# Where the low halves of the mixer's state are made: VectorE or GpSimd

## The edit

The function `state_lo` moves from VectorE's program to GpSimd's, with the same wait, operands and semaphore. On VectorE it was piece 10 (first half of the channels) and piece 15 (second half) of an iteration. On GpSimd both halves of batch `q // 2 - 1` stand at the head of every even quad `q`, before that quad's row scatters and result stores.

```diff
+            def state_lo(b, c):
+                pool.wait_ge(s_yh, 2 * b + c + 1)
+                nc.gpsimd.tensor_tensor(out=chl[:, 1, c, :], in0=vpad[:, c, PAD:PAD + T],
+                                        in1=chl[:, 0, c, :].bitcast(F32), op=ALU.subtract
+                                        ).then_inc(s_yl, 1)
...
             for q in range(QUADS):
+                if q % 2 == 0 and 0 <= q // 2 - 1 < B:
+                    for c in range(CB):
+                        state_lo(q // 2 - 1, c)
                 s = next((s for s in range(1, NSTAGES) if done < B0[s + 1] * S * TOPK), None)
...
-            def state_lo(b, c):
-                dve.wait_ge(s_yh, 2 * b + c + 1)
-                V.tensor_tensor(out=chl[:, 1, c, :], in0=vpad[:, c, PAD:PAD + T],
-                                in1=chl[:, 0, c, :].bitcast(F32), op=ALU.subtract
-                                ).then_inc(s_yl, 1)
...
-                elif n == 10 and is_batch(b):
-                    state_lo(b, 0)
...
-                elif n == 15 and is_batch(b):
-                    state_lo(b, 1)
```

## What the kernel has to compute

```python
# mixer (per batch), v and g have 256 channels
u = xn @ in_w + in_b
g, v = split(u, 2)
v = causal_dwconv(v) + (scan(decay, v) @ mix_w + mix_b)
s = res + (sigmoid(g) * v) @ out_w + out_b
# experts (per token, its top 2 of 8)
h = silu(x @ Wg[e]) * (x @ Wu[e])
out = sum(weight[e] * (h @ Wd[e]))
```

## Where the time went without the edit

| what | value |
|---|---|
| time, median of 3 runs | 670.86 us (670.62 to 671.73) |
| the profiled execution: its time | 671.33 us |
| its span in the profile | 669.6 us |
| TensorE busy | 590.1 us (88%) |
| VectorE busy | 517.2 us (77%) |
| ScalarE busy | 400.7 us (60%) |
| GpSimd busy | 392.1 us (59%) |
| chain that ended last | PE 69%, DVE 15%, issue 7%, ACT 4% |

### Profiler output for the unedited kernel

How to read it: one execution, slowest core, us unless ns; L and a number is a source line. 1 busy time by engine, 2 the same in 40 slices (tenths; PEclk the granted TensorE clock), 3 DMA queues, 4 the chain that set the end, 5 groups by cost and what they waited for, 6 DMA issues and landing times.

```text
span 669.6 us, 14552 instructions
## 1 busy us (share of the span) xinstructions
PE 590.1 (88%) x3608; PEld 511.1 (76%) x3609; DVE 517.2 (77%) x1132; ACT 400.7 (60%) x893; POOL 392.1 (59%) x356
## 2 busy tenths in 40 slices
PE   2666699897989999999999999999999999999940
PEld 1566578686868788888888888888888878787940
DVE  6886767778797978788887869788787878988513
ACT  4485566465564657576666667575766667564631
POOL 4177556777674757786455657533343345758643
PEclk9999999898999999999999999999999999999985
DMA  8991222121211211221111112111111422546463
GB/s 200 330 249 49 63 57 59 57 73 58 58 57 41 59 49 47 82 65 48 52 48 44 51 49 57 48 40 32 40 32 38 163 65 82 174 138 190 134 195 112
DMA packets 68399, 58.34 MB, mean 87 GB/s; under 512 B 10272, under 2 KB 59552, under 8 KB 68352
## 3 DMA queue, kind: packets, MB, share of 16 engines
q1 hardware_dynamic: 59200, 38.64, 21.1%
q0 software_dynamic: 9152, 19.13, 8.8%
HBM read 33.48 MB, written 24.26 MB: 86 GB/s over the span
## 4 chain that ended last, share of the span: by engine, by line
PE 69%; DVE 15%; issue 7%; ACT 4%; DMA 1%; SPq 1%; POOL 1%; POOLq 0%; DVEq 0%; ACTq 0%
PE bank L1556 15%; PE bank L1378 12%; PE bank L1380 12%; PE bank L1379 12%; PE bank L1546 7%; PE bank L1485 4%; DVE acc_gates L1209 4%; PE bank L1395 2%; DVE work L1352 2%; PE bank L1387 2%; PE bank L1515 2%; DVE vpad L1216 2%; DVE chl L1239 1%; DMA xn<-in_L_attn_x_dram 1%; ACT xn L655 1%
## 5 line engine op out<-in xcount | busy, mean ns | idle before, releaser
L601 POOL DMA_INDIRECT y_tok<-work,to_row x142 | 167.5, 1180 | 160.7 <-ACT work L798 138.0
L562 POOL DMA_INDIRECT sorted_x<-xn,rows x128 | 135.6, 1059 | 58.8 <-issue 52.2
L1209 DVE SCALAR_TENSOR_TENSOR acc_gates<-vpad,params,acc_gates 128x512 f32<-128x512 f32 (+1 forms) x192 | 156.9, 817 | 2.6 <-issue 0.4
L1556 PE MATMUL bank<-dn_w,hid_t 128*128 x1136 | 151.0, 276 | 0.9 <-ACT work L798 0.7
L1556 PEld LDWEIGHTS bank<-dn_w,hid_t 128*128 128x128 f32 x1136 | 138.8, 193 | 1.4 <-issue 1.3
L1378 PE MATMUL bank<-gu_w,xhl 128*128 x284 | 127.3, 448 | 5.6 <-DVE work L1352 2.4
L829 ACT ACTIVATE hid_t<-bank 128x512 f32<-128x512 f32 x142 | 84.6, 596 | 74.0 <-PE bank L1546 73.4
L1352 DVE TENSOR_TENSOR work<-work,bank 128x512 f32<-128x512 f32 x142 | 97.2, 684 | 27.6 <-PE bank L1380 16.0
L1380 PE MATMUL bank<-gu_w,xhl 128*128 x284 | 113.3, 399 | 0.0
L1379 PE MATMUL bank<-gu_w,xhl 128*128 x284 | 112.6, 396 | 0.0
L1290 DVE TENSOR_TENSOR xhl<-bank,xhl 128x128 fp32r<-128x128 f32 x142 | 40.7, 287 | 72.9 <-ACT xhl L789 72.3
(11 more groups left out here) (166 smaller groups left out, 907.7 us busy)
## 6 DMA issues: line engine op xcount, KB each, us to landing
work<-sorted_x SPq DMA_DIRECT2D x142, 66.5 KB, 1.9
y<-y_tok SPq DMA_DIRECT2D x12, 512.0 KB, 4.9
xn<-in_L_attn_x_dram SPq DMA_DIRECT2D x8, 512.0 KB, 7.1
y<-in_L_attn_x_dram SPq DMA_DIRECT2D x16, 256.0 KB, 3.2
out_dram<-y SPq DMA_DIRECT2D x16, 256.0 KB, 2.2
y_tok<-work,to_row POOLq DMA_INDIRECT x142
gu_w<-in_L_ffn_Wg_dram SPq DMA_DIRECT2D x8, 256.0 KB, 6.9
gu_w<-in_L_ffn_Wu_dram SPq DMA_DIRECT2D x8, 256.0 KB, 6.5
```

What stands on the lines that cost most here:

```text
L562: pool.indirect_dma_start(sorted_x[part_of(b)], bass.IndirectOffsetOnAxis(ap=rows[:, k, t:t + 1], axis=0), records[:, t, :], None).then_in ...
L601: pool.indirect_dma_start(y_tok[0 if t < PT0[1] else 1], bass.IndirectOffsetOnAxis(ap=to_row[:, t:t + 1], axis=0), y_ring[:, t % RING * D: ...
L1209: V.scalar_tensor_tensor(out=a, in0=vpad[:, c, k:k + T], scalar=dww_c[:, c * K + k:c * K + k + 1], in1=a, op0=ALU.mult, op1=ALU.add).then_ ...
L1556: last = mm(banks[YP][:, 0:D], hid_t[:, par, n * P:(n + 1) * P], dn_w[:, bass.ds(w + n * D, D)], start=(n == 0), stop=(n == HB - 1))
```

## Timing with the edit

Change in run time: +6.2%.

The changed kernel took 712.64 us (median of 6 runs, 710.27 to 714.09) against 671.08 us before (median of 6 runs, the three of the table among them): a ratio of 1.0616, 95% interval 1.0594 to 1.0639. That is 41.6 us slower. The profiled execution spans 709.8 us instead of 669.6 us.

The account below looks back on a forecast made before the run. TensorE was taken as busy without a break mid-run, with GpSimd late at three places. Stalls of 25 us, less 4 us and another 1 us or so, gave net about +20 us: 691 us, range 682 to 698.

Parts of the forecast that it names:

- At three places GpSimd is behind: At the first, fifteenth and sixteenth batch, TensorE's mix product was to wait for GpSimd's late pair; stalls sum to 25 us.
- the middle of the run unharmed: Mid-run, TensorE busy without a break: GpSimd ahead, the mix product does not wait, the subtractions taken from VectorE return nothing.
- The three stalls that were named: Mix product waits for GpSimd's pair: first batch about 11 us, fifteenth about 7 us, sixteenth about 7.5 us.
- What VectorE's lighter load gives back: 4 us from vanished product waits for VectorE and its work near the end; another 1 us or so in early iterations.

## Looking back

### Why the prediction was wrong

The direction was right, and so was the mechanism, a late place in GpSimd's queue; the list of late places was short by two, and the size came out at half: 20 us slower were forecast, 41.6 us were measured.

**The main cause.** GpSimd works through its queue in order. In five of sixteen iterations the pair, the two subtractions of a batch, stood behind other work there, so that TensorE's mix product waited for it: 42.0 us in five waits in the changed kernel's trace. With only these five pairs on GpSimd and the other eleven on VectorE the kernel took 712.23 us, the full loss; with these five and one neighbour back on VectorE it took 668.45 us, no loss. With VectorE doing every subtraction, but waiting until GpSimd's engine had come to the place, it still took 696.94 us, though GpSimd did only 0.11 us of work there and VectorE was held up at just three of the five places (batches 0, 4 and 9).

**The step that failed: "At three places GpSimd is behind", with the middle of the run unharmed.** There were five such places. When the last rows of a part (a group of batches whose sorted rows share one buffer) have been scattered, GpSimd sends eight scatters of blank rows, about 1.3 us each; then it adds `out_bias` and stores four result tiles, and the next pair stands behind all of that. In batch 4 the pair ran at 279.3 us though its input was ready at 269.2, and the mix product fell back another 9.9 us; in batch 9 another 5.2 us. That is 15 us of the 21.6 that the forecast lacked. The forecast took the whole middle for one kind of iteration. The trace of before has the 16 scatters of blanks, and GpSimd's timeline there shows the place of batch 4 as late:

```profile
265.25 1.04 POOL L577 DMA_INDIRECT sorted_x<-blank,blank_at  x1 [0.31 <-issue]
266.32 1.21 POOL L590 TENSOR_TENSOR xn<-xn,out_bias 128x512 f32<-128x512 f32 x1
...
271.78 0.96 POOL L601 DMA_INDIRECT y_tok<-work,to_row  x1 [0.30 <-issue]
```

The last of the four stores ends at 272.7 us, while the product of batch 4 started at 265.8.

**Not in the sum: the clock after a stall.** After the stall of batch 4 the granted clock was 0.50 (1.2 GHz) between 281.5 and 284.5 us and the matmuls of the mix product started 0.43 us apart instead of 0.23 us. Over the run TensorE was busy 6.0 us longer with the same matmuls. The mix products fell back a further 1.0 us behind batch 4 and 1.8 us behind batch 9, and the end of the run 2.6 us behind the last product, 5.4 us in all; that the slow clock makes these steps is argued from their place and size, and was not tested alone. The Trainium skill's page "TensorE: Matmul & The Clock Gate", section "What's actually happening", says that the throttled state is the default and that activity releases it; the trace agrees, with 0.50 directly after the idle stretch and 1.00 from 285 us.

**The three stalls that were named.** For the first batch 11 us were forecast and 10.7 measured. For the fifteenth and sixteenth 7 and 7.5 us were forecast, behind additions of x and sums of pairs in GpSimd's queue, and the products fell back 5.3 and 8.3 us; the two errors partly cancel. With the pair moved ahead of these additions and sums, still on GpSimd, the kernel took 694.13 us: these two stalls were read rightly, in cause and nearly in size.

**What VectorE's lighter load gives back.** 4 us were forecast, from waits of the product for VectorE and from VectorE's work near the end, and 1 more from slack in the early iterations. The changed kernel got back 4.6 us of its first stall (10.7 us late at batch 0, 6.1 at batch 3). With only the five late pairs on GpSimd, so that VectorE kept those of batches 1 to 3, 1.9 us came back (10.4 to 8.5). So some 2.7 us of the 4.6 go with the lighter VectorE and the rest with slack; that the total lies so near the forecast of 5 is partly luck. Without the late pairs, in the run of 668.45 us, the mix products are 4.5 us ahead at batch 3 and that lead doesn't grow, as TensorE has hardly a gap to fill there: the page of before has it busy 90% or more in every slice from 201 to 636 us.

**GpSimd's slower subtraction was no rival to the queue.** 1.21 us against 0.68 us: the pair takes 2.3 us where two on VectorE would take 1.4 us, and ten of them on GpSimd cost nothing in the run of 668.45 us. Where the queue is late, the pair's own time does add to the stall: with a memset of 0.11 us in its place and the subtractions on VectorE, the products of batches 0, 4 and 9 fell back 8.5, 7.7 and 4.2 us, against 10.7, 9.9 and 5.2 us.

### What to carry to other kernels

Before work moves to a half-idle engine, list for each iteration when its queue reaches the new place and when the consumer wants the result; one calm iteration says nothing about those with a burst (a part's end, a start, the combining at the end). An engine that is 60% busy can still hold up its consumer by 6 to 13 us at five moments, as here, and one late result stalls all engines that run in order. Choose the place within the queue first: the same operations, put ahead of four others of GpSimd near the end, were worth 18 us here.

### What was not expected of the hardware

GpSimd's sequencer ran well ahead of its engine while the engine had indirect transfers queued: a semaphore raised by the sequencer had arrived some 8 us before the records ahead of it ended (269.70 against 277.7 us). One raised by a memset of 0.11 us came in its place: VectorE started at 282.12 us, right behind the memset's end at 282.09. The Trainium skill's "Perfetto Trace Analysis", section "Sequencer Loop", says that a sequencer pushes engine instructions into a queue and executes control instructions itself; the trace agrees, by these 8 us.

GpSimd and VectorE do get in each other's way. In the kernel before, one subtraction on VectorE lasted 2.54 us instead of 0.68 us, beside two sums on GpSimd:

```profile
536.39 2.54 POOL L610 TENSOR_TENSOR y<-y 128x512 f32<-128x512 f32 x2
536.95 2.54 DVE L1239 TENSOR_TENSOR chl<-vpad,chl 128x512 fp32r<-128x512 f32 x1
```

It ended 0.56 us after the sums. The Trainium skill's "SBUF — State Buffer", section "SBUF: two separate sides", calls the port pair that the two engines share an exclusive lock held for a whole instruction; these two rows fit that, as VectorE was done only after the sums. In the changed kernel a scan of the same batch lasted 4.12 us instead of 1.21 us, beside the sums and half a pair:

```profile
559.95 2.54 POOL L616 TENSOR_TENSOR y<-y 128x512 f32<-128x512 f32 x2
560.50 4.12 DVE L1225 TENSOR_TENSOR_SCAN vpad<-params,vpad 128x512 f32<-128x512 f32 x1
562.44 1.09 POOL L597 TENSOR_TENSOR chl<-vpad,chl 128x512 fp32r<-128x512 f32 x1
```

The mix product of this batch, 13, started 32.2 us after that of batch 12 in the kernel before and 32.6 us in the changed one, but 30.5 us with the pair moved ahead of the sums. So this is hardly a part of the 41.6 us, but some 2 us of the 18.5 that the moved place gave go with it.

In the changed kernel VectorE lost instructions of 23.7 us but only 13.2 us of busy time (517.2 to 504.0); 6.3 us of the difference are its scans, which went from 38.9 to 45.2 us in all. That the lock is the reason for the long scans was not tested.
